# Queries in rows of tokens, squares summed on VectorE, rows turned by fp32 transposes

## The chip, the cores and the metric

One Trainium2 chip, all 8 NeuronCores. Every core computes one half (256 tokens) of one of four sequences. The time is device microseconds of the slowest core for one execution. The engines in the profile are PE (TensorE matmuls), PEld (TensorE weight loads), DVE (VectorE), ACT (ScalarE), POOL (GpSimd) and SP (the DMA queue).

## The reference

Two layers with gates: a state-space mixer and a ternary feed-forward, then a cross-attention and a mixture of experts. The change lies in the cross-attention of the second layer:

```python
q = (hidden_states @ Wq).reshape(B, Sq, H, D)          # H = 16 heads, D = 128
k = (encoder_hidden_states @ Wk).reshape(B, Skv, H, D)
v = (encoder_hidden_states @ Wv).reshape(B, Skv, H, D)
q = rmsnorm(q, gq)      # x * rsqrt(mean(x^2) + 1e-5) * g, over D
k = rmsnorm(k, gk)
scores = einsum('bqhd,bkhd->bhqk', q, k) / sqrt(D)
attn = softmax(scores, axis=-1)
out = einsum('bhqk,bkhd->bqhd', attn, v).reshape(B, Sq, H * D) @ Wo
```

Here `hidden_states` is the layer-normed x (512 wide), and the context has 512 rows of 256.

## The kernel before

Products that need nearly fp32 accuracy are made in three passes of the fp32r type: each operand is split into a rounded part (`hi`, written by ScalarE) and a remainder (`lo`, a subtraction on VectorE or GpSimd), and hi*hi, hi*lo and lo*hi are added in one bank.

The attention works its 16 heads in 8 pairs p (`NP = 8`), heads a = 2p and b = 2p + 1. A core has `TT = 2` tiles of 128 tokens and `ST = 4` tiles of context rows. For a pair:

- `keys(p, m)` projects the context with tokens on the partitions, ScalarE squares the bank (`keys_squares`), VectorE sums (`keys_sums`), GpSimd takes the power -1/2 (`key_norm`), VectorE scales (`keys_normed`), TensorE transposes (`keys_turned`), and the result is split (`key_hi`, `key_lo`).
- `queries(p)` (L1507) gives the queries already turned: features on the partitions, 256 tokens in the columns, two heads in one bank. The weight is the stationary operand. `query_hi` (L813) on ScalarE first squares the bank into `c_qsq`, then rounds the bank into `c_q`. `query_squares` on TensorE (L1522) sums the squares over the partitions, by four products of a 128x128 tile with a column of ones. `query_squares` on VectorE (L1108) scales these sums, and `query_norm` (L545) on GpSimd makes the factors `c_rq` and `c_nrq`. `query_lo` on VectorE takes the remainder.
- `scores(h)` multiplies queries and keys, without the query's norm. That comes in through the scale of the exponential. `maxima(h)` on VectorE takes the row extremes times `c_nrq`, `softmax(h)` on ScalarE the exponentials times `c_rq`, `sums` the reciprocal, `probs` on GpSimd the product, `turn(h)` transposes the probabilities by eight fp32 transposes, `turned_hi` and `turned_lo` split them, `head(h)` multiplies by the values, `head_hi` and `head_lo` split, `output(p)` projects.

The order of every engine is written out by hand, and each engine runs its list in that order, waiting on semaphores. The results of `keys`, `keys_turned`, `queries`, `turn` and `head` take turns in a ring of four PSUM banks (4 to 7). `ring_orders` (L131) lists the order in which TensorE fills them and the order in which VectorE frees them. `ring_free(w)` makes TensorE wait until the content four places before has been freed; `c_free` counts the freed banks in that second order, so a wait for one is a wait for all before it. In the ring the first key bank of pair p + 2 takes the place of the first turned bank of head b.

In the loop over p TensorE does: scores(b), turn(a), queries(p + 1) (for p = 0 already before the loop), keys_turned(p + 1, 0), head(a), turn(b), keys_turned(p + 1, 1), square products (p + 1), keys(p + 2, 0), scores of the next pair's head, head(b), keys(p + 2, 1), output(p). In the last turn of the loop (p = 6) there are no more keys to project. ScalarE before the loop does query_hi(0), softmax(0), the weights of the next pairs, query_hi(1); then in the loop turned_hi(a), softmax(b), query_hi(p + 1), and so on.

Of the kernel before, what the change touches and what calls it, by code (L numbers as in the profile page):

```python
# [130 lines left out]
def ring_orders():  # L131

    keys = [("K", 0, 0), ("K", 0, 1), ("KT", 0, 0), ("KT", 0, 1)], [("K", 1, 0), ("K", 1, 1)]
    rows, queries = [("X", 0), ("X", 1)], [("Q", 0), ("QS", 0), ("Q", 1)]
# [3 lines left out]
    for p in range(NP):  # L138
        a, b, n, m = 2 * p, 2 * p + 1, p + 1 < NP, p + 2 < NP
        if not n:  # L140
# [5 lines left out]
        middle = (([("Q", p + 1)] if p else []) + [("KT", p + 1, 0), ("O", a), ("T", b, 0), ("T", b, 1), ("KT", p + 1, 1),  # L146
                                                  ("QS", p + 1)])
# [23 lines left out]
def build(nc, small_in, x_own, x_gate, ctxT_in, in_wT, xp_w, dtT, ffn_w, down_s, value_w, attn_w, expert_w, out):  # L171
# [82 lines left out]
    c_qsq = ctxT[:, 0, :].rearrange("p (m s) -> p m s", m=2)  # L254
# [4 lines left out]
    c_qms = sb("c_qms", [P, 2 * TT])  # L259
    c_rq = sb("c_rq", [P, 2, 2 * TT])  # L260
    c_nrq = sb("c_nrq", [P, 2, 2 * TT])
    c_nmax = sb("c_nmax", [P, 2, TT])
    c_sum = sb("c_sum", [P, 2, TT])
    c_rsum = sb("c_rsum", [P, 2, TT])
# [52 lines left out]
     c_rq_s, c_nrq_s, c_score, c_nmax_s, c_exp, c_rsum_s, c_prob, c_wo, c_x) = (  # L317
        sem("c_" + s) for s in
        ("const", "ctx_hi", "ctx_lo", "ring", "free", "eps", "ksq", "kss", "rk", "hi", "qsq", "rq", "nrq",
# [72 lines left out]
    for w in RING_LIST:  # L392
        if w[0] in ("KT", "X", "Q", "T", "O"):
            HI[w] = len(HI) + 1
# [24 lines left out]
    with nc.Block() as block:  # L419
# [67 lines left out]
        def _(pool):  # L487
# [45 lines left out]
            for t in range(FT):  # L533
                if t in START_SPLITS and t < FT - 1:
                    pair_lo(pool, *START_SPLITS[t])
                if t == KEYS_AT:

                    pool.wait_ge(c_ctx_lo, 1)
                    for m in range(2):
                        nc.gpsimd.memset(c_ksq[m][:, :, HD:HD + 1], EPS).then_inc(c_eps, 1)  # L540
                if t == KEYS_AT + 1:
# [62 lines left out]
        def _(act):  # L604
# [207 lines left out]

            def query_hi(p):  # L813
                w = ("Q", p)
                act.wait_ge(c_ring, c_done(w))
                if p:
                    act.wait_ge(c_ring, c_done(("QS", p - 1)))
                nc.scalar.activation(c_qsq[:, :, :].rearrange("p m s -> p (m s)"), ring_bank(w)[:, :], ACT.Square
                                     ).then_inc(c_qsq_s, 1)
                need(act, c_score, 2 * p * TT)  # L820
                ring_hi(w, c_q[:, 0].rearrange("p m s -> p (m s)"))

            def softmax(h):
                p, m = divmod(h, 2)
                for j in range(TT):
                    act.wait_ge(c_nmax_s, h * TT + j + 1)
                    if h >= 2:
# [4 lines left out]
                                         scale=c_rq[:, p % 2, m * TT + j:m * TT + j + 1],  # L832
# [24 lines left out]

            query_hi(0)
# [3 lines left out]
            query_hi(1)  # L862
            for p in range(NP - 1):
# [6 lines left out]
                softmax(b)  # L870
                if p:
# [858 lines left out]
```

## Time and profile before

| | |
|---|---|
| median of 3 runs | 403.35 us (403.21 to 408.85) |
| the profiled execution | 403.5 us |
| its span on the slowest core | 401.5 us (cores 397.5 to 401.5) |
| TensorE busy | 364.6 us, 91% |
| VectorE busy | 279.8 us, 70% |
| ScalarE busy | 253.4 us, 63% |
| GpSimd busy | 236.2 us, 59% |
| the stage of the change | about 172 to 318 us of the span |

The difference of 2.0 us between the profiled execution and its span lies around the first and the last instruction. Busy shares are means over stages with different limits. What an instruction is worth is read from the chain of waits of its own stage: the chain goes back from the last instruction, at each step to what released it. A piece in it that stands on another engine's work is time in which nothing else was ready. Matmul records overlap: in the chain a group of TensorE instructions has the time by which it moves the chain on, while the mean of one record is longer than the spacing of two.

### The profile page before, as it was taken

What the parts mean: (1) busy time and instruction counts of PE and PEld (TensorE: products, weight loads), DVE (VectorE), ACT (ScalarE), POOL (GpSimd) and SP (SyncE); (2) the same over time, 40 slices, a digit from 0 to 9 for tenths busy, and PEclk for the clock granted to TensorE, in tenths of its full rate; (3) what the DMA queues carried; (4) which work ended last, traced back from release to release, by engine and by line L of the source; (5) the groups of instructions that cost most, each with busy time, mean ns of one, the idle gap of its engine ahead of it and who ended that gap; (6) DMA issues with size and microseconds to landing.
All of it is one profiled execution on the core that took longest, in us unless ns stands there. A gap on an engine that the chain in (4) does not pass through costs nothing.

```text
span 401.5 us, 6361 instructions; the slowest of 8 cores (397.5 to 401.5 us)
## 1 busy us (share of the span) xinstructions
PE 364.6 (91%) x2320; PEld 314.1 (78%) x2320; DVE 279.8 (70%) x453; ACT 253.4 (63%) x411; POOL 236.2 (59%) x156
## 2 busy tenths in 40 slices
PE   4979888888779999989999999999999799979996
PEld 2347666666569899867899989998997599969895
DVE  1689999999656666865576766767676658852444
ACT  2579999999745566527586876868675463362510
POOL 2027999999740014455686688799664146564550
PEclk9979999999889999989999999999999989989999
DMA  7829910000127764202847212221700032437101
GB/s 187 282 36 271 284 69 2 0 2 0 40 89 244 197 218 132 78 4 62 236 118 213 80 52 80 55 80 51 210 2 1 0 91 70 171 144 267 48 0 54
DMA packets 9454, 42.38 MB, mean 106 GB/s; under 512 B 1008, under 2 KB 1136, under 8 KB 7888
## 3 DMA queue, kind: packets, MB, share of 16 engines
q1 hardware_dynamic: 9424, 41.97, 35.4%
q8 instruction: 19, 0.31, 0.3%
q14 instruction: 11, 0.09, 0.1%
HBM read 41.41 MB, written 0.56 MB: 105 GB/s over the span
## 4 chain that ended last, share of the span: by engine, by line
PE 51%; DVE 23%; issue 12%; POOL 6%; ACT 5%; DMA 3%; SPq 0%; DVEq 0%; ACTq 0%; POOLq 0%
PE bank L376 17%; DVE state L997 9%; PE bank L1634 6%; PE bank L1517 6%; PE bank L1569 5%; PE bank L1440 4%; PE bank L1548 3%; POOL e_w L562 3%; PE bank L1312 2%; DMA f_raw<-ffn_w 2%; DVE u L955 2%; PE bank L1491 2%; ACT e_w L849 1%; PE bank L1451 1%; PE bank L1527 1%
## 5 line engine op out<-in xcount | busy, mean ns | idle before, releaser
L997 DVE TENSOR_TENSOR_SCAN state<-bank,drive 128x512 f32<-128x512 f32 x64 | 73.7, 1208 | 0.2
L514 POOL TENSOR_TENSOR drive<-du,Brow 128x1024 f32<-128x1024 f32 x30 | 69.6, 2390 | 6.7 <-DMA Brow<-B_rows 6.7
L404 POOL TENSOR_TENSOR c_w<-c_raw,c_w 128x1024 fp32r<-128x1024 f32 (+1 forms) x24 | 50.9, 2123 | 32.9 <-ACT c_w L755 32.9
L562 POOL TENSOR_TENSOR e_w<-e_raw,e_w 128x2048 fp32r<-128x2048 f32 (+1 forms) x9 | 40.9, 4542 | 27.7 <-ACT e_w L849 18.6
L1634 PE MATMUL bank<-e_xT,e_w 128*128 128x256 f32 x384 | 50.8, 294 | 2.9 <-POOL e_w L562 2.9
L1634 PEld LDWEIGHTS bank<-e_xT,e_w 128*128 128x128 f32 x384 | 49.7, 202 | 4.3 <-POOL e_w L562 3.9
L665 ACT ACTIVATE bank<-delta,aneg 128x512 f32<-128x512 f32 x64 | 42.8, 690 | 0.0
L1440 PEld LDWEIGHTS bank<-f_xT,f_w 128*128 128x128 f32 x264 | 33.2, 194 | 2.0 <-DVE f_w L411 1.3
L1440 PE MATMUL bank<-f_xT,f_w 128*128 128x256 f32 x264 | 34.1, 286 | 0.5 <-DVE f_w L411 0.3
L557 POOL TENSOR_SCALAR c_p<-c_p,c_rsum 128x512 f32<-128x512 f32 x32 | 22.8, 725 | 17.8 <-DVE c_rsum L1131 17.8
L1371 PE MATMUL bank<-ident,state 128*128 128x128 f32 x128 | 20.3, 283 | 9.4 <-DVE state L997 9.4
L830 ACT ACTIVATE c_p<-bank,c_nmax,c_rq 128x512 f32<-128x512 f32 x32 | 24.6, 781 | 5.5 <-DVE c_p L1124 5.5
L849 ACT ACTIVATE e_w<-e_raw 128x3072 fp32r<-128x3072 f32 (+1 forms) x10 | 22.6, 2258 | 8.7 <-PE bank L376 6.4
L1517 PE MATMUL bank<-c_xT,c_w 128*128 128x256 f32 x192 | 26.5, 297 | 0.1
L1124 DVE TENSOR_SCALAR_CACHE_REDUCE c_p<-bank,c_nrq 128x512 f32<-128x512 f32 x32 | 22.6, 747 | 5.1 <-POOL c_nrq L551 3.0
L530 POOL TENSOR_TENSOR c_rk<-c_kss,minus_half 128x4 f32<-128x4 f32 x16 | 22.0, 1376 | 6.3 <-DVE c_kss L1046 6.3
L1517 PEld LDWEIGHTS bank<-c_xT,c_w 128*128 128x128 f32 x192 | 25.1, 203 | 0.5 <-issue 0.3
L376 PE MATMUL bank<-c_w,c_ctx 128*128 128x256 f32 x192 | 25.2, 281 | 0.0
L376 PE MATMUL bank<-c_k,c_q 128*128 128x512 f32 x96 | 24.9, 394 | 0.2 <-DVE c_q L1059 0.2
L1371 PEld LDWEIGHTS bank<-ident,state 128*128 128x128 f32 x128 | 14.7, 143 | 12.8 <-DVE state L997 12.7
L671 ACT ACTIVATE ysc<-bank,xdT 128x512 f32<-128x512 f32 x30 | 20.5, 682 | 6.6 <-PE bank L1371 6.6
L1355 PE MATMUL bank<-v_w_first,ctx_all 128*128 128x256 f32 x96 | 24.0, 397 | 0.0
(188 smaller groups left out, 801.6 us busy)
## 6 DMA issues: line engine op xcount, KB each, us to landing
e_raw<-expert_w SPq DMA_DIRECT2D x8, 1536.0 KB, 8.0
f_raw<-ffn_w SPq DMA_DIRECT2D x11, 768.0 KB, 5.0
c_raw<-attn_w SPq DMA_DIRECT2D x16, 512.0 KB, 4.4
Brow<-B_rows SPq DMA_DIRECT2D x3, 1024.0 KB, 15.1
c_raw<-attn_w SPq DMA_DIRECT2D x8, 256.0 KB, 4.0
v_w_first<-value_w SPq DMA_DIRECT2D x1, 1536.0 KB, 14.2
xz<-x_gate SPq DMA_DIRECT2D x1, 1024.0 KB, 10.0
Brow<-B_rows SPq DMA_DIRECT2D x2, 512.0 KB, 7.8
```

Source lines behind the costliest of these rows:

```text
L376: i = nc.tensor.matmul(o, a, m, start=(n == 0), stop=(n == len(steps) - 1))
L404: eng.tensor_tensor(c_w[:, p % 2, 1, at:to], c_raw[:, at:to], c_w[:, p % 2, 0, at:to].bitcast(F32), ALU.subtract).then_inc(c_wlo[w], 1)
L514: nc.gpsimd.tensor_tensor(drive[:, n % 2, two], du[:, two, :], bc(Brow[:, n, :].unsqueeze(1), [P, 2, S]), ALU.mult).then_inc(a_drive_pool, 1)
L562: nc.gpsimd.tensor_tensor(e_w[e % E_SPLIT][:, 1, first:last], e_raw[:, e % E_RAW, first:last], e_w[e % E_SPLIT][:, 0, first:last].bitcast( ...
L665: nc.scalar.activation(bank[at % DECAY_BANKS][:, :], delta[:, t, :], ACT.Exp, scale=aneg[:, t * NS + n:t * NS + n + 1]).then_inc(a_decay, 1)
L830: nc.scalar.activation(c_p[:, h % 2, j, :], score_bank(h, j)[:, :], ACT.Exp, bias=c_nmax[:, h % 2, j:j + 1], scale=c_rq[:, p % 2, m * TT + ...
L849: nc.scalar.activation(e_w[e % E_SPLIT][:, 0, first:last], e_raw[:, e % E_RAW, first:last], ACT.Copy).then_inc(e_whi, last - first)
L997: nc.vector.tensor_tensor_scan(state[:, n % 2, t], bank[at % DECAY_BANKS][:, :], drive[:, n % 2, t], 0.0, ALU.mult, ALU.add).then_inc(a_sc ...
L1371: i = nc.tensor.transpose(bank[o][:, t * P:(t + 1) * P], state[:, n % 2, t, T + j * P:T + (j + 1) * P], ident[:, :])
L1440: i = nc.tensor.matmul(bank[4 + 2 * (t % 2) + which][:, 0:T], f_w[:, t % F_SPLIT, w, which, k * P:(k + 1) * P], f_xT[:, v, k, :], start=(n ...
L1517: i = nc.tensor.matmul(o[:, m * T:(m + 1) * T], weight(p, WQ, k * HW + m * HD, HD)[w], c_xT[:, v, k, :], start=(n == 0), stop=(n == len(ST ...
L1634: last = nc.tensor.matmul(bank[4 + 2 * (e % 2) + which][:, i * T:(i + 1) * T], e_w[e % E_SPLIT][:, w, which, k * EI + i * P:k * EI + (i + ...
```

## The change

- `queries(p)` makes the queries in rows of tokens: the tokens (`c_xT`) are the stationary operand, the weights for both heads of the pair (256 columns) move. There are again 2 x 12 products of 256 columns.
- VectorE copies that bank to SBUF (`query_out`, `c_qn`), which frees the bank.
- ScalarE squares the copy (`query_squares`) into `c_qsq`, which has one more column that holds EPS; VectorE sums along the row (`query_sums`). The square products on TensorE and the scaling on VectorE are gone.
- TensorE turns the copy by four fp32 transposes into a bank (`queries_turned`, the ring's entry "QT" in place of "QS"). `query_hi` and `query_lo` split that bank.
- Orders: on TensorE the query transposes stand after `turn(b)` and ahead of `keys_turned(p + 1, 1)`. On ScalarE `query_squares(p + 1)` stands behind `key_hi(p + 1, 0)` (for p = 0 in the old place of `query_hi(1)`, ahead of the loop), and `query_hi(p + 1)` between `turned_hi(b)` and `key_hi(p + 1, 1)`. On VectorE `query_out` stands where `query_lo` stood, `query_lo(p + 1)` between `turned_lo(b)` and `key_lo(p + 1, 1)`, and `query_sums(p + 1)` where the scaling stood.

```diff
-    rows, queries = [("X", 0), ("X", 1)], [("Q", 0), ("QS", 0), ("Q", 1)]
+    rows, queries = [("X", 0), ("X", 1)], [("Q", 0), ("QT", 0), ("Q", 1)]
...
-        middle = (([("Q", p + 1)] if p else []) + [("KT", p + 1, 0), ("O", a), ("T", b, 0), ("T", b, 1), ("KT", p + 1, 1),
-                                                  ("QS", p + 1)])
+        middle = (([("Q", p + 1)] if p else []) + [("KT", p + 1, 0), ("O", a), ("T", b, 0), ("T", b, 1), ("QT", p + 1),
+                                                  ("KT", p + 1, 1)])
...
-                pool.wait_ge(c_free, FREED["QS", p] + 1)
-                nc.gpsimd.tensor_tensor(c_rq[:, p % 2, :], c_qms[:, :], minus_half[:, 0:2 * TT], ALU.pow
+                pool.wait_ge(c_qss_s, p + 1)
+                nc.gpsimd.tensor_tensor(c_rq[:, p % 2, :], c_qss, minus_half[:, 0:2 * TT], ALU.pow
...
+            def query_squares(p):          # ScalarE
+                act.wait_ge(c_free, FREED["Q", p] + 1)
+                need(act, c_qss_s, p)
+                nc.scalar.activation(c_qsq[:, :, 0:HD], c_qn[:, :, :, :].rearrange("p j m d -> p (j m) d"), ACT.Square,
+                                     scale=HD ** -0.5).then_inc(c_qsq_s, 1)
             def query_hi(p):
-                w = ("Q", p)
-                act.wait_ge(c_ring, c_done(w))
-                if p:
-                    act.wait_ge(c_ring, c_done(("QS", p - 1)))
-                nc.scalar.activation(c_qsq[:, :, :].rearrange("p m s -> p (m s)"), ring_bank(w)[:, :], ACT.Square
-                                     ).then_inc(c_qsq_s, 1)
                 need(act, c_score, 2 * p * TT)
-                ring_hi(w, c_q[:, 0].rearrange("p m s -> p (m s)"))
+                ring_hi(("QT", p), c_q[:, 0].rearrange("p m s -> p (m s)"))
...
+            query_squares(0)
             query_hi(0)
             softmax(0)
             pair_hi(1, "O")
             pair_hi(2, "K")
-            query_hi(1)
+            query_squares(1)
...
                 turned_hi(a)
                 softmax(b)
+                key_hi(p + 1, 0)
                 if p:
-                    query_hi(p + 1)
-                key_hi(p + 1, 0)
+                    query_squares(p + 1)
                 head_hi(a)
                 turned_hi(b)
+                query_hi(p + 1)
                 key_hi(p + 1, 1)
...
+            def query_out(p):              # VectorE
+                w = ("Q", p)
+                dve.wait_ge(c_ring, c_done(w))
+                if p:
+                    dve.wait_ge(c_ring, c_done(("QT", p - 1)))
+                    dve.wait_ge(c_qsq_s, p)
+                nc.vector.tensor_copy(c_qn[:, :, :, :].rearrange("p j m d -> p (j m d)"), ring_bank(w)[:, :]
+                                      ).then_inc(c_free, 1)
+            def query_sums(p):
+                dve.wait_ge(c_qsq_s, p + 1)
+                if p == 0:
+                    dve.wait_ge(c_eps, 3)
+                need(dve, c_rq_s, p)
+                nc.vector.reduce_sum(c_qss, c_qsq, AX_X).then_inc(c_qss_s, 1)
...
+            query_out(0)
+            query_sums(0)
             query_lo(0)
-            query_squares(0)
             maxima(0)
             sums(0)
             for p in range(NP - 1):
                 maxima(b)
                 if not p:
-                    query_lo(1)
+                    query_out(1)
                 turned_lo(a)
                 if p:
                     keys_normed(p + 1, 1)
                 sums(b)
                 if p:
-                    query_lo(p + 1)
+                    query_out(p + 1)
                 key_lo(p + 1, 0)
                 head_lo(a)
                 turned_lo(b)
+                query_lo(p + 1)
                 key_lo(p + 1, 1)
-                query_squares(p + 1)
+                query_sums(p + 1)
...
-                for m in range(2):
+                for j in range(TT):
...
-                        i = nc.tensor.matmul(o[:, m * T:(m + 1) * T], weight(p, WQ, k * HW + m * HD, HD)[w], c_xT[:, v, k, :],
-                                             start=(n == 0), stop=(n == len(STEPS) - 1))
+                        i = nc.tensor.matmul(o[:, j * HW:(j + 1) * HW], c_xT[:, v, k, j * P:(j + 1) * P],
+                                             weight(p, WQ, k * HW, HW)[w], start=(n == 0), stop=(n == len(STEPS) - 1))
...
-            def query_squares(p):
-                w = ("QS", p)
-                pe.wait_ge(c_qsq_s, p + 1)
+            def queries_turned(p):
+                w = ("QT", p)
+                pe.wait_ge(c_free, FREED["Q", p] + 1)
                 o = ring_free(w)
                 for m in range(2):
                     for j in range(TT):
-                        t = nc.tensor.matmul(o[:, m * TT + j:m * TT + j + 1], c_qsq[:, m, j * P:(j + 1) * P],
-                                             ones_col[:, :], start=True, stop=True)
+                        t = nc.tensor.transpose(o[:, m * T + j * P:m * T + (j + 1) * P], c_qn[:, j, m, :], ident[:, :])
                 t.then_inc(c_ring, 1)
             def scores(h):
-                pe.wait_ge(c_free, max(FREED["Q", p], FREED["KT", p, m]) + 1)
+                pe.wait_ge(c_free, max(FREED["QT", p], FREED["KT", p, m]) + 1)
...
                 head(a)
                 turn(b)
+                queries_turned(p + 1)
                 keys_turned(p + 1, 1)
-                query_squares(p + 1)
```

## Rows read from the trace of the kernel before

**Rows 1.** Windows, a pair: length; busy (count) PE, PEld, DVE, ACT, POOL; clock; DMA

```profile
211.86:229.54 17.68, 17.68 (x130) 16.48 (x130) 12.45 (x26) 12.94 (x25) 12.85 (x11) 1.00 0.51 145
```

**Rows 2.** Chain of waits, the same pair: start us, us, engine, output, line, count

```profile
222.54 2.88 PE bank L1517 x24
...
227.28 0.87 PE bank L1548 x8
228.16 0.54 PE bank L1491 x4
228.70 0.85 PE bank L1527 x8
```

**Rows 3.** Groups by line and form, whole span: operation, shapes, count | busy us, mean ns

```profile
L1124 DVE TENSOR_SCALAR_CACHE_REDUCE c_p<-bank,c_nrq 128x512 f32<-128x512 f32 x32 | 22.6, 747 | 5.1 <-POOL c_nrq L551 3.0 <-PE bank L376 1.7
...
L1491 PE MATMUL bank<-ident,c_kn 128*128 128x128 f32 x64 | 9.6, 275 | 0.0
...
L1141 DVE SCALAR_TENSOR_TENSOR c_o<-bank,gains,c_o 128x256 fp32r<-128x256 f32 x16 | 7.7, 484 | 6.8 <-ACT c_o L762 6.8
...
L1059 DVE TENSOR_TENSOR c_q<-bank,c_q 128x512 fp32r<-128x512 f32 x8 | 5.5, 690 | 11.6 <-ACT c_q L760 11.6
...
L1046 DVE TENSOR_REDUCE c_kss<-c_ksq 128x4 f32<-128x516 f32 x8 | 5.4, 680 | 0.0
```

**Rows 4.** Timeline, behind `turn(b)` of a pair: start us, us, engine, line, operation

```profile
227.82 1.08 ACT L760 ACTIVATE c_pT<-bank 128x512 fp32r<-128x512 f32 x2
...
228.45 1.29 DVE L1059 TENSOR_TENSOR c_pT<-bank,c_pT 128x512 fp32r<-128x512 f32 x2
...
228.79 0.69 ACT L762 ACTIVATE c_k<-bank,gqk 128x512 fp32r<-128x512 f32 x1
229.38 1.48 PEld L376 LDWEIGHTS bank<-c_w,c_ctx 128*128 128x128 f32 x12
...
230.31 0.15 DVE L1112 TENSOR_SCALAR c_qms<-bank 128x4 f32<-128x4 f32 x1
...
230.79 1.23 PEld L376 LDWEIGHTS bank<-c_k,c_q 128*128 128x128 f32 x6
...
232.34 0.74 DVE L1124 TENSOR_SCALAR_CACHE_REDUCE c_p<-bank,c_nrq 128x512 f32<-128x512 f32 x1
...
234.35 0.77 ACT L830 ACTIVATE c_p<-bank,c_nmax,c_rq 128x512 f32<-128x512 f32 x1
```

**Rows 5.** Chain of waits, start of the stage

```profile
174.41 4.72 PE bank L1517 x24
...
179.15 0.60 ACT ctx_all L818
...
181.01 1.66 PE bank L376 x6
...
188.42 1.65 ACT c_p L830 x4
```

**Rows 6.** Timeline, the second head at the start of the stage

```profile
186.37 0.75 DVE L1124 TENSOR_SCALAR_CACHE_REDUCE c_p<-bank,c_nrq 128x512 f32<-128x512 f32 x1 [1.28 <-PE bank L376]
...
187.47 1.08 ACT L760 ACTIVATE c_pT<-bank 128x512 fp32r<-128x512 f32 x2
...
189.65 0.50 PE L376 MATMUL bank<-c_pT,c_vhi 128*128 128x256 f32 x2 [0.54 <-DVE c_pT L1059]
```

**Rows 7.** Chain of waits, the last queries

```profile
302.29 1.02 POOL c_rq L548
```

**Rows 8.** Windows, ahead of and in the first query products (columns as in rows 1)

```profile
170.95:172.75 1.80, 0.00 (x1) 0.03 (x1) 1.14 (x7) 0.60 (x1) 1.09 (x2) 1.00 0.00 0
...
176.00:178.20 2.20, 2.20 (x12) 2.20 (x12) 1.52 (x3) 0.00 (x0) 1.89 (x2) 0.50 0.00 0
```

**Rows 9.** Timeline, pair p = 5

```profile
279.78 1.36 POOL L557 TENSOR_SCALAR c_p<-c_p,c_rsum 128x512 f32<-128x512 f32 x2
...
281.25 0.86 PEld L1548 LDWEIGHTS bank<-ident,c_p 128*128 128x128 f32 x8 [0.93 <-DVE c_k L1064]
```

More of the change, by code:

```diff
@@ L258, in build @@
     c_rk = sb("c_rk", [P, ST * 2])
-    c_qms = sb("c_qms", [P, 2 * TT])
+    c_qsq = sb("c_qsq", [P, 2 * TT * (HD + 1)])[:, :].rearrange("p (j d) -> p j d", d=HD + 1)
     c_rq = sb("c_rq", [P, 2, 2 * TT])
     c_nrq = sb("c_nrq", [P, 2, 2 * TT])
-    c_nmax = sb("c_nmax", [P, 2, TT])
-    c_sum = sb("c_sum", [P, 2, TT])
-    c_rsum = sb("c_rsum", [P, 2, TT])
+    c_rows = sb("c_rows", [P, 4, 2 * TT])
+    c_nmax, c_sum, c_rsum = (c_rows[:, i, :].rearrange("p (a j) -> p a j", a=2) for i in range(3))
+    c_qss = c_rows[:, 3, :]
     sb = Plan(nc, first, middle)
@@ L316, in build @@
     (c_const, c_ctx_hi, c_ctx_lo, c_ring, c_free, c_eps, c_ksq_s, c_kss_s, c_rk_s, c_hi, c_qsq_s,
-     c_rq_s, c_nrq_s, c_score, c_nmax_s, c_exp, c_rsum_s, c_prob, c_wo, c_x) = (
+     c_qss_s, c_rq_s, c_nrq_s, c_score, c_nmax_s, c_exp, c_rsum_s, c_prob, c_wo, c_x) = (
         sem("c_" + s) for s in
-        ("const", "ctx_hi", "ctx_lo", "ring", "free", "eps", "ksq", "kss", "rk", "hi", "qsq", "rq", "nrq",
+        ("const", "ctx_hi", "ctx_lo", "ring", "free", "eps", "ksq", "kss", "rk", "hi", "qsq", "qss", "rq", "nrq",
          "score", "nmax", "exp", "rsum", "prob", "wo", "x"))
@@ L392, in build @@
     for w in RING_LIST:
-        if w[0] in ("KT", "X", "Q", "T", "O"):
+        if w[0] in ("KT", "X", "QT", "T", "O"):
             HI[w] = len(HI) + 1
@@ L540, in _ @@
                         nc.gpsimd.memset(c_ksq[m][:, :, HD:HD + 1], EPS).then_inc(c_eps, 1)
+                    nc.gpsimd.memset(c_qsq[:, :, HD:HD + 1], EPS).then_inc(c_eps, 1)
                 if t == KEYS_AT + 1:
@@ L1101, in _ @@
                         key_lo(0, m)
+            def query_out(p):
[12 more added lines that the diff above has]
+                nc.vector.reduce_sum(c_qss, c_qsq, AX_X).then_inc(c_qss_s, 1)
             def query_lo(p):
                 hi, lo = (c_q[:, h].rearrange("p m s -> p (m s)") for h in range(2))
-                ring_lo(("Q", p), lo, hi)
-            def query_squares(p):
-                w = ("QS", p)
-                dve.wait_ge(c_ring, c_done(w))
-                need(dve, c_rq_s, p)
-                nc.vector.tensor_scalar(c_qms[:, :], ring_bank(w)[:, 0:2 * TT], 1.0 / HD, EPS, ALU.mult, ALU.add
-                                        ).then_inc(c_free, 1)
+                ring_lo(("QT", p), lo, hi)
             def maxima(h):
@@ L1516, in queries @@
                             pe.wait_ge(*((c_free, FREED["X", k // 2] + 1) if v else (c_hi, HI["X", k // 2])))
-                        i = nc.tensor.matmul(o[:, m * T:(m + 1) * T], weight(p, WQ, k * HW + m * HD, HD)[w], c_xT[:, v, k, :],
-                                             start=(n == 0), stop=(n == len(STEPS) - 1))
+                        i = nc.tensor.matmul(o[:, j * HW:(j + 1) * HW], c_xT[:, v, k, j * P:(j + 1) * P],
+                                             weight(p, WQ, k * HW, HW)[w], start=(n == 0), stop=(n == len(STEPS) - 1))
                 i.then_inc(c_ring, 1)
-            def query_squares(p):
-                w = ("QS", p)
-                pe.wait_ge(c_qsq_s, p + 1)
+            def queries_turned(p):
+                w = ("QT", p)
+                pe.wait_ge(c_free, FREED["Q", p] + 1)
                 o = ring_free(w)
@@ L1583, in _ @@
             residual(0)
-            query_squares(0)
+            queries_turned(0)
             scores(0)
```

6 lines of the change are left out of this document (3 added, 3 removed).

## The prediction

> **What bounds the kernel now.** I read the page first for the shape of the span, then the stage that the change touches: the attention of layer 1, which works its 16 heads in 8 pairs p, heads a = 2p and b = 2p + 1. The table by windows shows one pair of the steady part [rows 1]: 17.68 us, TensorE busy in all of it, VectorE in 12.45, ScalarE in 12.94, GpSimd in 12.85, granted clock 1.00 (the 2.4 GHz level). The chain of waits for the same pair [rows 2] has no engine but TensorE in it. So there a TensorE instruction costs its spacing, and the others' work is free as long as it arrives in time. That isn't so at the two ends. The chain at the start of the stage [rows 5] and at its end [rows 7] passes from engine to engine, since nothing else is ready for TensorE. I therefore cost the change three times: in the steady pairs, at the start (p = 0), at the end (the last pair's queries).
>
> **What is removed and added, for each pair.** The 24 query products stay 24, now with tokens as the stationary operand: 2.88 us before [rows 2], the same columns after, so nothing. TensorE loses the four square products, 0.85 us on the chain, and gets four transposes; four transposes of the keys in the same place took 0.54 us, and the eight of `turn` 0.87 us, so 0.44 more when they follow other transposes [rows 2]. That is 0.41 us less TensorE work per pair.
>
> One transpose record lasts 275 ns [rows 3], but the eight of `turn` fit in 0.87 us, 0.11 us apart: the records overlap. The Trainium skill ("TensorE: Matmul & The Clock Gate", Part 4: PE-mode transpose) gives about 275 ns for a transpose in a kernel. The record agrees; added up as a cost it would make four transposes 1.10 us and the change 0.25 us dearer per pair instead of 0.41 cheaper, and the sum below would end about 2.5 us higher over six pairs. The spacing in the chain decides, and I keep 0.44.
>
> VectorE loses the 0.15 us scaling of the sums [rows 4] and gains a copy of a 128x512 bank and a reduction of 128x516. The reduction is already there for the keys, 0.68 us [rows 3]. The copy has no row; a half-width operation from the bank takes 0.48 and a full-width one with an accumulator 0.75 [rows 3], and I take 0.68, that of the full-width query remainder out of the same bank, which it most resembles. So VectorE gets 12.45 + 0.68 + 0.68 - 0.15 = 13.66 us of 17.68. ScalarE keeps its square and its rounded copy, only in other places. GpSimd keeps its power and sign; one more small memset lies in the stage before, where GpSimd waits.
>
> **The steady pairs.** What matters is the moved work: `query_hi` and `query_lo` now stand behind `turn(b)`, and the next scores wait for them (they waited for results of long before). By rows 4: ScalarE rounds the two turned banks from 227.82 for 1.08 us, and its next instruction starts at 228.79. That slot now belongs to `query_hi`; the query transposes end about 228.16 + 0.44, with 0.1 to 0.2 for the semaphore, so it starts on time and ends near 229.40. VectorE takes the two remainders from 228.45 for 1.29 us; its third instruction starts near 229.70 and ends at 230.40. Scores of the next head may start at about 230.5. TensorE gets there so: key projections need the bank of the first turned remainder, free at 228.45 + 0.64 = 229.09, plus 0.1; they started at 229.38, and now at about 229.2, not 0.41 earlier. The scores then start 0.17 earlier than 230.79, at 230.62, 0.1 after `query_lo` allows them. So a steady pair gains 0.17 us, for the six pairs that project more keys: **-1.0**. The cover is thin: any lateness over 0.1 us on that path turns the gain into a stall.
>
> The norm factors come later: the reduction ends at about 231.7 where the small scaling, from 230.31 for 0.15, ended at 230.46, so with GpSimd's 1.01 + 0.2 and its gaps the factors are there at about 233.15 and `maxima` starts at 233.3 instead of 232.34. The first maximum is then ready at about 234.1, and the exponentials started at 234.35 anyway [rows 4], held by the head projection of ScalarE. This costs nothing; without those 0.25 us every later probability moves. Behind the later power on GpSimd stand the query weights' remainder (2.4 us), the key norms and the probabilities: the weights are needed a pair later, the key norm comes about 0.45 us late to VectorE, and VectorE has idle time for it.
> In one pair there is no cover: at p = 5 GpSimd also splits an expert's weights and its probabilities, from 279.78 for 1.36 us, already release `turn(b)` at 281.25 [rows 9]. Key norms late by 0.45 us move all of that: **+0.45**.
>
> **The start.** Before: square from 179.15, then rounding and remainder, scores at 181.01 [rows 5]. After: copy 179.17 to 179.8; four transposes behind the residual, to 180.5; square beside them; rounded queries 180.55 to 181.15; reduction to 181.23; remainder to 181.9; scores at 181.95. That is 0.94 later, and so is the second head's scores. Its `maxima` started at 186.37 [rows 6] and now starts at 187.31, and on VectorE `query_out(1)` stands behind it: two maxima of 0.75 us [rows 3] with some overlap keep VectorE 1.35 us, so the copy runs 188.66 to 189.3. ScalarE's `query_squares(1)` waits for that copy, and behind it in ScalarE's order stand `turned_hi(0)` and `softmax(1)`. So the square runs 189.37 to 190.0, the turned banks start at 189.87 in place of 187.47 [rows 6], and the exponentials at 190.82 in place of 188.42 [rows 5]. Their sums, the probabilities and `turn(1)` follow in a chain without slack: **+2.4**, of which 0.94 is the longer path to the first scores and about 1.45 the new place of ScalarE behind VectorE.
>
> **The end.** The last queries have no key projections behind them to hide under. The power started at 302.29, right behind the scaling [rows 7]. Now query remainder (0.6 of spacing) stands ahead of the key remainder, and a 0.68 us reduction in place of the small scaling: the key remainder moves by 0.60, the end of the sums by 0.60 + 0.53 = 1.13. The chain goes on through factors, maxima, exponentials and probabilities: **+1.15**. The scores wait for `query_lo` at 302.1, 1.0 later than before, inside that.
>
> **Sum** against the profiled execution's own 403.5 us: +2.4 - 1.0 + 0.45 + 1.15 = +3.0, so 406.5; its time is 0.15 over the median of 403.35, hence 406.4.
>
> **Rivals.**
> 1. *Clock at the start.* At the start TensorE waited 0.54 us for the first turned remainders and began the head products at 189.65 [rows 6]. Now the work ahead of that wait ends 0.94 later and the remainders come 2.4 later, so it waits 0.54 + 2.4 - 0.94 = 2.0 us there, and again before `turn(1)`. A wait of 1.80 us (170.95 to 172.75) followed by thin transposes stood ahead of a fall of the granted clock to 0.50, the 1.2 GHz level, from 176.00 to 178.20 [rows 8]. There the query products took 4.72 us [rows 5] where 2.88 are usual, so such a fall costs 1.8: 408.2. Against it: at the start of the pairs, dense products lie right ahead of the first wait and between the two. The Trainium skill ("TensorE: Matmul & The Clock Gate", Part 4) adds that transposes don't count as activity for the gate; by that, more transposes make the fall likelier. A steady pair [rows 1] holds 24 transposes (16 of probabilities, 8 of keys) at clock 1.00, so by the trace only waits are dangerous.
> 2. *The saving is kept.* If the turned remainder comes a little sooner than I read, the pairs gain the full 0.41: -2.5 in place of -1.0, and with p = 5 unhurt and the copy at 0.48 us: about 403.4 to 404.5, no visible change. For it: the transposes come forward. Against: bank and remainder chain start with `turn(b)`, which doesn't move.
> 3. *VectorE's work falls on the path* (the other side of 2%). If the steady scores wait for the whole of VectorE's extra 1.21 us, because in-order waits (`query_out` for queries, `query_sums` for the square) push `query_lo` back, each of six pairs ends 1.05 later than before: +6.3 and the +4.0 of start, p = 5 and end, 413.7. It exceeds 2% (8.1 us) from (8.1 - 4.0) / 6 = 0.68 us per pair. For it: the cover is 0.1 us. Against: VectorE is idle 5.2 us of a pair, and the copy falls in the place where it waited for ScalarE's rounding (11.6 us over the eight pairs [rows 3]).
> 4. *Faster by more than 2%* would need 1.3 us a pair, three times what TensorE saves; nothing shows that.
>
> **How the numbers follow.** My forecast has 0.55, rival 1 0.15 (within 2% too), rival 2 0.14, rival 3 0.12 (slower), rival 4 0.02, something else within 2% 0.02. About 2% is what a measurement here can tell from no change. Faster 0.02, same 0.55 + 0.15 + 0.14 + 0.02 = 0.86, slower 0.12. The range goes down to 403.0 (rival 2 with the short copy) and up to 410.3: rival 1's 408.2 and 0.35 us of stall in each of six pairs.
>
> **What would show it.** A steady pair of 17.5 us with only TensorE in its chain; key projections waiting on a turned remainder; four query transposes at 0.11 us spacing; at the start ScalarE idle before `query_squares(1)` until VectorE's copy, and `turn(1)` 2.4 us later against the stage's first query product; at the end 1.15 us more from the last turned remainder to the factors. Steady pairs of 18.5 us or more, with score products waiting for the query remainder, would prove rival 3; a clock row below 1.00 between 190 and 200 us, rival 1. I am wrong if the copy or the reduction takes much over 0.75 us or if the scores wait on something that I took as early.

## The result, and the profile after

| | before | after |
|---|---|---|
| median of 21 runs each, in turn on the same chips | 403.86 us | 407.98 us |
| ratio after to before | | 1.0092, 95% interval 1.0077 to 1.0107 |
| the profiled execution | 403.5 us | 407.9 us |
| its span on the slowest core | 401.5 us | 405.8 us (cores 398.1 to 405.8) |
| first residual product of the stage to its row statistics | 138.3 us (cores 138.05 to 138.5) | 141.5 us (cores 141.45 to 141.9) |

The kernel became slower by 0.9%: 3.7 us of 403.86, with 3.1 to 4.3 inside the interval. The ratio is taken from the fast executions of both kernels alone, so it gives 3.7 us where the medians of all executions differ by 4.1. That is under 2%, but the interval leaves out no change at all. The forecast was 3.0 us.

The last line of the table is the measure that the rest of this part goes by. The whole span of after varies between cores by 7.7 us, the stage by 0.4; the granted clock is 1.00 in all eight cores from 184 to 320 us and varies elsewhere. The mean of the stage over the eight cores is 138.3 us before and 141.6 after. I cut the stage into pieces. **Start**: from the first product with the residual to the first transpose of `turn(1)`. **p = 0**: from there to the first key projections, which open a long block of 42 products in the chain of waits. **p = 1 to 5**: from each such block to the next. **End**: from the block of p = 5 to the row statistics.

| us | start | p = 0 | 1 | 2 | 3 | 4 | 5 | end | stage |
|---|---|---|---|---|---|---|---|---|---|
| before, core 7 | 12.92 | 2.29 | 17.70 | 17.68 | 17.68 | 17.79 | 18.56 | 33.67 | 138.29 |
| after, core 4 | 15.37 | 2.19 | 17.56 | 17.51 | 17.52 | 17.55 | 18.78 | 35.01 | 141.49 |

The busy times of the whole span, from the page of after:

```profile
PE 362.4 (89%) x2288; PEld 311.6 (77%) x2288; DVE 287.9 (71%) x461; ACT 253.6 (62%) x411; POOL 236.2 (58%) x157
```

TensorE works 2.2 us less than before and VectorE 8.1 us more, and the kernel is slower. The totals can't say why. The steady pair can, by the table by windows (columns as in [rows 1]):

```profile
213.99:231.50 17.51, 17.37 (x124) 15.99 (x125) 13.53 (x27) 12.95 (x26) 12.83 (x11) 1.00 0.44 159
```

It is 0.17 us shorter than in [rows 1]. The chain of waits of the same pair is no longer TensorE's alone:

```profile
224.75 2.88 PE bank L1533 x24
...
229.59 0.39 ACT c_o L763
...
230.03 0.61 ACT c_pT L761
...
230.66 0.70 DVE c_pT L1063
...
231.50 1.60 PE bank L376 x12
```

Against [rows 2]: the square products are gone, the query products still take 2.88, and the key projections (231.50) wait for `turned_lo(b)`, which frees their bank. That remainder waits for ScalarE, which rounds the turned probabilities (230.03) only behind the result of head(a), `c_o` (229.59). The timeline of the same place shows who is in time:

```profile
230.03 1.08 ACT L761 ACTIVATE c_pT<-bank 128x512 fp32r<-128x512 f32 x2
...
230.21 0.60 PE L1543 MATMUL bank<-ident,ctx_all 128*128 128x128 f32 x4
...
231.00 0.61 ACT L761 ACTIVATE c_q<-bank 128x512 fp32r<-128x512 f32 x1
231.47 1.44 PEld L376 LDWEIGHTS bank<-c_w,c_ctx 128*128 128x128 f32 x12 [0.35 <-issue]
...
231.87 0.68 DVE L1063 TENSOR_TENSOR c_q<-bank,c_q 128x512 fp32r<-128x512 f32 x1
...
232.83 1.23 PEld L376 LDWEIGHTS bank<-c_k,c_q 128*128 128x128 f32 x6
```

Counted from ScalarE's first rounding of the turned banks, the key projections start at +1.44 (before +1.56, [rows 4]) and the scores at +2.80 (before +2.97).

The start, in the chain of waits of after:

```profile
179.07 0.70 DVE ctx_all L1115
...
181.88 1.66 PE bank L376 x6
...
187.91 0.76 DVE c_p L1138 x3
188.67 0.61 DVE ctx_all L1115
...
189.30 0.04 ACT c_qsq L818
...
189.84 1.07 ACT c_pT L761 x2
```

and its timeline, in brackets how long each had been idle and for what:

```profile
189.30 0.63 ACT L818 ACTIVATE c_qsq<-ctx_all 128x512 f32<-128x512 f32 x1 [2.43 <-DVE ctx_all L1115]
...
191.79 0.51 PE L376 MATMUL bank<-c_pT,c_vhi 128*128 128x256 f32 x2 [1.82 <-DVE c_pT L1063]
```

`ctx_all` at L1115 is the copy `c_qn`, which lies in that buffer. The end, in the chain of waits of after:

```profile
301.54 0.61 ACT c_pT L761
...
302.17 1.29 DVE c_pT L1063 x2
...
303.97 0.74 DVE c_k L1068
304.71 0.61 DVE c_rows L1123
...
305.39 1.02 POOL c_rq L549
```

From the rounding of the turned banks to GpSimd's power it is 305.39 - 301.54 = 3.85 us. In the chain of waits of before the same rounding is

```profile
299.56 0.61 ACT c_pT L760
```

and the power stands at 302.29 [rows 7]: 2.73 us.

### The profile page after: what moved, and what is told of

Its sections match the earlier page's. It is cut to its first block, busy times and chain, and to the rows that moved or that the text cites. A ratio compares the mean times of both kernels' runs of the same rounds, so it can differ in the third digit from the quotient of the medians.

```text
span 405.8 us, 6314 instructions; the slowest of 8 cores (398.1 to 405.8 us)
## 1 busy us (share of the span) xinstructions
PE 362.4 (89%) x2288; PEld 311.6 (77%) x2288; DVE 287.9 (71%) x461; ACT 253.6 (62%) x411; POOL 236.2 (58%) x157
## 4 chain that ended last, share of the span: by engine, by line
PE 52%; DVE 24%; ACT 9%; issue 8%; POOL 5%; DMA 1%; DVEq 0%; SPq 0%; ACTq 0%; POOLq 0%
PE bank L376 18%; DVE state L1001 9%; PE bank L1649 6%; PE bank L1456 6%; PE bank L1533 6%; PE bank L1584 5%; POOL e_w L563 3%; PE bank L1328 2%; PE bank L1563 2%; ACT bank L666 2%; PE bank L1467 2%; DVE c_pT L1063 2%; DVE u L959 2%; PE bank L365 1%; ACT c_pT L761 1%
## 5 line engine op out<-in xcount | busy, mean ns | idle before, releaser
L1001 DVE TENSOR_TENSOR_SCAN state<-bank,drive 128x512 f32<-128x512 f32 x64 | 72.5, 1201 | 1.3 <-ACT bank L666 1.3
L1649 PE MATMUL bank<-e_xT,e_w 128*128 128x256 f32 x384 | 51.8, 298 | 2.9 <-POOL e_w L563 2.9
L1456 PEld LDWEIGHTS bank<-f_xT,f_w 128*128 128x128 f32 x264 | 34.6, 202 | 1.8 <-DVE f_w L411 1.0
L1456 PE MATMUL bank<-f_xT,f_w 128*128 128x256 f32 x264 | 35.4, 294 | 0.2
L558 POOL TENSOR_SCALAR c_p<-c_p,c_rows 128x512 f32<-128x512 f32 x32 | 22.8, 728 | 12.9 <-DVE c_rows L1145 12.9
L832 ACT ACTIVATE c_p<-bank,c_rows,c_rq 128x512 f32<-128x512 f32 x32 | 24.6, 779 | 5.8 <-DVE c_p L1138 5.8
L1533 PE MATMUL bank<-c_w,c_xT 128*128 128x256 f32 x192 | 26.0, 294 | 0.0
L376 PEld LDWEIGHTS bank<-c_w,c_ctx 128*128 128x128 f32 x192 | 23.4, 188 | 2.5 <-issue 2.3
L1533 PEld LDWEIGHTS bank<-c_w,c_xT 128*128 128x128 f32 x192 | 24.7, 199 | 0.3 <-issue 0.2
L376 PE MATMUL bank<-c_pT,c_vhi 128*128 128x256 f32 x120 | 22.8, 288 | 2.1 <-DVE c_pT L1063 2.1
```

The costliest lines, as they stand in the source:

```text
L376: i = nc.tensor.matmul(o, a, m, start=(n == 0), stop=(n == len(steps) - 1))
L558: nc.gpsimd.tensor_scalar(c_p[:, h % 2, j, :], c_p[:, h % 2, j, :], c_rsum[:, h % 2, j:j + 1], 1.0, ALU.mult, ALU.mult).then_inc(c_prob, 1)
L832: nc.scalar.activation(c_p[:, h % 2, j, :], score_bank(h, j)[:, :], ACT.Exp, bias=c_nmax[:, h % 2, j:j + 1], scale=c_rq[:, p % 2, j * 2 + ...
L1001: nc.vector.tensor_tensor_scan(state[:, n % 2, t], bank[at % DECAY_BANKS][:, :], drive[:, n % 2, t], 0.0, ALU.mult, ALU.add).then_inc(a_sc ...
L1456: i = nc.tensor.matmul(bank[4 + 2 * (t % 2) + which][:, 0:T], f_w[:, t % F_SPLIT, w, which, k * P:(k + 1) * P], f_xT[:, v, k, :], start=(n ...
L1533: i = nc.tensor.matmul(o[:, j * HW:(j + 1) * HW], c_xT[:, v, k, j * P:(j + 1) * P], weight(p, WQ, k * HW, HW)[w], start=(n == 0), stop=(n ...
```

## The experiments

Theory: three separate losses or gains, at three places. The start is late because ScalarE's square of the second queries stands behind VectorE's copy. The pairs keep only 0.17 of 0.41 us, because TensorE waits there for a bank and not for its own work. The end is late because VectorE's list grew. Rivals: transposes cost their full record, and VectorE's added work binds in every pair.

On the chip of the first four runs, cores 0 to 3 had a lower mean granted clock in every kernel (0.93 to 0.96), so the stages of those four are read from cores 4 to 7.

**1. The copy ahead of the maxima.** One exchange on VectorE, at p = 0.

```diff
-                maxima(b)
                 if not p:
                     query_out(1)
+                maxima(b)
```

> VectorE copies the second pair's queries ahead of the maxima of head 1 instead of behind them, at the start of the stage alone. My theory: 1.45 us of the start's loss is ScalarE standing behind that copy. From the end of the first query products to the first transpose of head 1's probabilities it was 12.74 us before the change and 15.19 after it; here 13.7, so 1.45 us less than after, and 1.0072 instead of 1.0092 of the time before in percent terms about +0.55%. ScalarE's second square then starts right behind its weight roundings, not at 189.3. Rival: the loss at the start is the longer path to the first scores, repeated through TensorE's order; then the distance stays at 15.2 or gains 0.3 at most, because the copy ahead of the maxima delays them.

Start 13.8 to 14.1 us in place of 15.3 to 15.6: 1.5 us back. Pairs and end as in after. Here the rounding of the turned banks no longer stands behind the copy (chain of waits, core 5):

```profile
186.93 0.89 ACT c_pT L761 x2
```

So the new place of ScalarE behind VectorE cost 1.5 us. What is left is 0.9 to 1.2 us, and the first scores of after are 0.95 late, counted from the first residual product (181.88 - 178.87, before 181.01 - 178.95). The theory of the start holds.

**2. The query transposes ahead of `turn(b)`, in all pairs.** They move on TensorE, ScalarE, VectorE and in the ring.

```diff
-        middle = (([("Q", p + 1)] if p else []) + [("KT", p + 1, 0), ("O", a), ("T", b, 0), ("T", b, 1), ("QT", p + 1),
+        middle = (([("Q", p + 1)] if p else []) + [("KT", p + 1, 0), ("O", a), ("QT", p + 1), ("T", b, 0), ("T", b, 1),
                                                   ("KT", p + 1, 1)])
...
+                    query_hi(p + 1)
                 turned_hi(b)
-                query_hi(p + 1)
...
+                    query_lo(p + 1)
                 turned_lo(b)
-                query_lo(p + 1)
...
+                    queries_turned(p + 1)
                 turn(b)
-                queries_turned(p + 1)
```

The lines are written out here; in the kernel of this run they stand under conditions that are always true.

> Query transposes, their rounding and remainder stand ahead of turn(b) on all three engines and in the ring, in every pair, so the key projections' bank no longer follows the turned probabilities. My theory: TensorE saves 0.41 us per pair and lost 0.24 of it to the wait for that bank; a steady pair goes from 17.51 to about 17.27 us, and at the end the scores no longer wait for the query remainder, so about 0.5 us less there: 2 us less than after in all, near +0.4% over before. Rival (a transpose costs its 275 ns record, so nothing was hidden): a steady pair stays at 17.5 us or gets longer. Rival (other engines set 17.5 us too): 17.4 to 17.5, with a new engine in the chain.

On core 4 the pairs p = 1 to 4 stayed at 17.42 to 17.55: the expected 17.27 did not come. The chain of waits (core 4) shows why:

```profile
227.31 0.39 ACT c_o L764
...
227.75 0.61 ACT c_q L762
...
228.38 0.70 DVE c_q L1067
...
229.22 5.83 PE bank L377 x42
```

The key projections take the bank four places back in the ring, and that is now the bank of the query remainder. It is ready just as late, because ScalarE rounds the queries behind `head_hi(a)`, where it had rounded the turned bank. The wait changed its name. At the two places where the probabilities, and so `turn(b)`, are late themselves it did help, which fits that: the first key projections came 1.50 us behind `turn(1)` (2.19 in after), and p = 4 and 5 together took 35.6 to 35.7 in place of 36.3. So the stage became 1.6 us shorter or a little more, near the 2 us expected, but by other pieces than the steady pairs that were to give most of it.

**3. Four more query transposes in pairs 1 to 6.**

```diff
-                for m in range(2):
+                for m in [0, 1, 0, 1] if 0 < p < NP - 1 else range(2):
```

> The four query transposes are issued twice in pairs 1 to 6 (same result). My theory: 0.44 us more TensorE work, of which 0.23 to 0.25 falls into the wait for the key projections' bank, so a steady pair is 17.7 us, 0.2 more than the 17.51 after the change, 1.2 us in all. Rival (275 ns each, not overlapped): 0.85 to 1.1 us more per pair, 18.4 us or more, 5 to 6.6 us in all.

The long blocks in the chain of waits (core 4):

```profile
228.63 0.87 PE bank L1543 x8
...
229.94 5.73 PE bank L376 x42
...
247.60 5.73 PE bank L376 x42
```

17.66 us a pair, against 17.51 to 17.56 in after: +0.1, where +0.2 was expected. Over the pairs p = 1 to 3 the mean is 17.62 on cores 4 to 7, beside 17.57 on the eight cores of after. Four transposes at their record of 274 ns would have been +1.10 less a cover of 0.3 at most. The eight query transposes now stand in the chain, with 0.87 us or 0.11 each. So transposes in this stage cost their spacing, and most of the added 0.44 us is hidden in the wait for the bank. At p = 0 less is hidden: 2.37 us in place of 2.19.

**4. A second reduction on VectorE in pairs 1 to 6**, into columns that nothing reads.

```diff
                 need(dve, c_rq_s, p)
+                if 0 < p < NP - 1:
+                    nc.vector.reduce_sum(part("alog")[:, 4 * p:4 * p + 4], c_qsq, AX_X)
                 nc.vector.reduce_sum(c_qss, c_qsq, AX_X).then_inc(c_qss_s, 1)
```

> VectorE's new reduction is issued twice in pairs 1 to 6 (the second result goes unused), 0.6 us more VectorE work ahead of the norm factors. My theory: TensorE sets the pair, the maxima start 0.6 later, the exponentials about 0.4 later, and the slack ahead of the next transposes of probabilities takes it: a steady pair stays within 17.5 to 17.7 us. Rival (VectorE's work is on the path): each pair gets 0.6 us longer, 18.1 us, 3.6 us in all.

The long blocks in the chain (core 4):

```profile
229.18 5.78 PE bank L376 x42
...
246.70 5.82 PE bank L376 x42
...
265.94 0.60 DVE small L1124
```

The steady pairs of this core stay at 17.52 to 17.54 with 0.68 us more on VectorE. p = 4 and 5 together take 36.9 in place of 36.3. So rival 3 is out: VectorE has the room, except where GpSimd has none. There the added reduction (`small`, 265.94) stands in the chain with a spacing of 0.60 us, GpSimd's whole list follows it without a wait, and all 0.60 comes through.

**5. The changed kernel again**, on another chip, beside runs 6, 7 and 9.

> The changed kernel unchanged, as the measure for the others on this chip: +0.9% over before; from the first residual product to the first row statistics after the stage 141.5 us against 138.3.

Start 15.3 to 15.65, p = 1 to 4 at 17.51 to 17.66 each, end 34.8 to 35.0: the same stage. Ratio to before 1.011 (1.007 to 1.015). The groups by line and form give the durations that had no row before:

```profile
L1115 DVE COPY ctx_all<-bank 128x512 f32<-128x512 f32 x8 | 5.5, 690 | 2.7 <-PE bank L1533 2.7
L1123 DVE TENSOR_REDUCE c_rows<-c_qsq 128x4 f32<-128x516 f32 x8 | 5.4, 680 | 0.7 <-ACT c_qsq L818 0.7
...
L1543 PE MATMUL bank<-ident,ctx_all 128*128 128x128 f32 x32 | 4.9, 274 | 0.2 <-DVE ctx_all L1115 0.2
```

**6. Query transposes ahead of `turn(b)` for the last pair alone** (the edit of run 2 under `if p == NP - 2`).

> Query transposes with rounding and remainder ahead of turn(b) in the last pair only. My theory: at the end of the stage the scores no longer wait for the query remainder, but the chain goes through the key remainder and the sums of squares, which stay where they are, so the end (last chain of 42 products to the row statistics, 33.65 before, 34.95 after) gains 0.2 at most: 34.75; the steady pairs stay at 17.5. Rival: the query remainder ahead of the scores is what makes the end late, then the end returns to about 33.9.

End 34.85 to 35.0: nothing gained. The sums still come behind both remainders. (Run 2, with this order in every pair, had 34.6 to 34.75. Its block of p = 5 is 5.59 to 5.67 us long, here it is 5.78 to 5.91, so most of that gain lies inside that block.)

**7. The sums early.** `query_sums` moves ahead on VectorE, `query_lo` stays.

```diff
                 key_lo(p + 1, 0)
+                query_sums(p + 1)
                 head_lo(a)
                 turned_lo(b)
                 query_lo(p + 1)
                 key_lo(p + 1, 1)
-                query_sums(p + 1)
```

> VectorE's reduction of the squares stands right behind key_lo(p + 1, 0), ahead of head_lo(a), some 3.5 us earlier. My theory: the end loses its 0.53 us of longer sums and the key remainder ahead of it: 34.95 becomes 33.9 or less, where the scores are now the later input; pair p = 5, late by GpSimd's late factors, loses its 0.4 us (two last pairs 36.3 becomes 35.8); steady pairs stay at 17.5, since their factors were hidden. Rival (the later remainder of the queries, not the norm, makes end and p = 5 late): both keep their lengths.

End 34.6 to 34.8, where 33.9 or less was expected; p = 4 and 5 together shorter by 0.2, where 0.4 was expected. The factors are early now, and the chain of waits (core 4) has moved over to the scores:

```profile
299.28 1.29 DVE c_pT L1063 x2
300.57 0.61 DVE c_q L1063
...
301.22 3.79 PE bank L376 x21
```

**8. Both for the last pair**: runs 6 and 7 together.

> The early reduction together with the query transposes ahead of turn(b) in the last pair; alone the first brought the end from 34.9 to 34.65 us and the second left it at 34.9. My theory: the end has two inputs that are each about 1 us late, the norm factors and the scores behind the query remainder, so only both together help: the end becomes 33.7 to 34.1. Rival (one leg counts and the rest of the end's loss is elsewhere, in the bank order or ScalarE): 34.5 or more.

End 33.4 to 33.6, 1.4 us less than in after and 0.2 less than before in the mean. (Core 2 is left out of the stage and of p = 0 here: its granted clock was 0.89 from 190 to 220 us, and its stage took 142.6.) Chain of waits (core 4), where TensorE now goes from the key transposes straight into the products:

```profile
300.92 0.60 PE bank L1514 x4
...
301.52 3.80 PE bank L377 x21
```

Two legs (inputs of the same step that come by different ways) were late by about 1 us each: sums to factors, and query remainder to scores. Removing one alone gave 0.0 and 0.2, removing both 1.4.

**9. An order made for the new work.** Both key transposes first, then head(a), query transposes, `turn(b)`; the splits in the same order; square and sums behind them; and the copy of run 1.

```diff
-        middle = (([("Q", p + 1)] if p else []) + [("KT", p + 1, 0), ("O", a), ("T", b, 0), ("T", b, 1), ("QT", p + 1),
-                                                  ("KT", p + 1, 1)])
+        middle = (([("Q", p + 1)] if p else []) + [("KT", p + 1, 0), ("KT", p + 1, 1), ("O", a), ("QT", p + 1),
+                                                  ("T", b, 0), ("T", b, 1)])
...
                 key_hi(p + 1, 0)
-                if p:
-                    query_squares(p + 1)
+                key_hi(p + 1, 1)
                 head_hi(a)
-                turned_hi(b)
                 query_hi(p + 1)
-                key_hi(p + 1, 1)
+                turned_hi(b)
+                if p:
+                    query_squares(p + 1)
...
                 keys_turned(p + 1, 0)
+                keys_turned(p + 1, 1)
...
                 head(a)
-                turn(b)
                 queries_turned(p + 1)
-                keys_turned(p + 1, 1)
+                turn(b)
```

> Both key transposes behind the query products, then head(a), query transposes, turn(b), key projections; the copy ahead of the maxima at the start; the squares behind the turned banks. The key projections' bank now follows head(a)'s remainder, which is early. My theory: with that wait gone a steady pair takes TensorE's own 17.27 us; start 13.8 in place of 15.4, stage near 137.3 against 138.3 before and 141.5 after: 0.2 to 0.3% faster than before, 1% faster than after. Rival (another engine sets a pair to 17.5 us, or transposes cost more than their spacing): pairs stay at 17.5, stage near 139.

Pairs of 17.19 to 17.34, start 13.8 to 14.1, p = 4 and 5 together 34.9 to 35.1, stage 136.4 to 136.85. The chain of waits of a pair (core 4) has only TensorE in it again:

```profile
222.71 0.87 PE bank L1507 x8
223.59 1.44 PE bank L376 x12
225.02 0.44 PE bank L1543 x4
225.46 0.87 PE bank L1563 x8
226.33 0.76 PE bank L376 x5
```

and TensorE is busy in all of the pair between the blocks at 209.00 and 226.33, by the table by windows of core 4:

```profile
209.00:226.33 17.33, 17.33 (x125) 16.12 (x125) 13.59 (x27) 12.85 (x25) 12.84 (x11) 1.00 0.48 144
```

That is 0.35 us less than in [rows 1]. Over the eight cores the pairs p = 1 to 3 have a mean of 17.26 us, beside 17.71 before and 17.57 in after: the whole 0.41 that TensorE saves is kept. The stage is shorter than the 137.3 expected. Part of that is p = 0, 1.15 us in place of 2.19: both key transposes and the query transposes now lie ahead of `turn(1)`, which is late there anyway. Against before, the stage still loses 1 us at the start and 1 at the end, and gains it back at p = 0, in the pairs and at p = 5. The whole kernel took 401.65 us beside 403.86: ratio 0.9955 (0.9934 to 0.9977).

**10. The same, with square and sums early** in p = 4 and p = 6 (`early = p in (4, NP - 2)`).

> keys_first, with square and reduction of the queries ahead of head(a)'s rounding and remainder in the loop turns p = 4 and p = 6. My theory: the factors come 2 us earlier there, so pairs 4 and 5 together lose up to 0.4 us of 35.0 and the end up to 0.6 of 34.7; stage 136.7 becomes near 136: 0.6% faster than before. Rival: the chain at p = 5 and at the end hangs on other inputs (GpSimd's list, the query remainder), then both keep their lengths, and ScalarE's square ahead of head(a)'s rounding costs 0.3 us.

End 34.0 in place of 34.7. p = 4 and 5 are unchanged, where 0.4 less was expected: the chain of waits (core 4) still goes through GpSimd there, whose list between two calls of `probs` is full:

```profile
267.99 1.94 POOL c_rk L530
269.94 2.37 POOL e_w L416
272.31 2.35 POOL c_w L404
```

Stage 135.6 to 136.2. The kernel took 399.5 us beside 404.9: ratio 0.9901 (0.9867 to 0.9935). This is faster than both kernels.

Start, p = 4 and 5 together, end, the stage, and the median time beside that of before on the same chip:

| run | start | 4 and 5 | end | stage | us / before |
|---|---|---|---|---|---|
| before | 12.9 | 36.2 to 36.4 | 33.7 | 138.3 | |
| after | 15.3 to 15.6 | 36.3 to 36.4 | 34.8 to 35.0 | 141.5 to 141.9 | 407.98 / 403.86 |
| 1 copy ahead | 13.8 to 14.1 | 36.3 to 36.4 | 34.9 | 139.8 to 140.4 | 409.2 / 407.8 |
| 2 turned first | 15.35 to 15.65 | 35.6 to 35.7 | 34.6 to 34.75 | 139.75 to 140.0 | 409.5 / 407.8 |
| 3 double turn | 15.4 | 36.4 to 36.55 | 34.7 to 34.8 | 141.7 to 142.1 | 413.6 / 407.8 |
| 4 double sum | 15.35 to 15.64 | 36.9 | 34.85 to 35.0 | 141.95 to 142.4 | 410.6 / 407.8 |
| 5 after again | 15.3 to 15.65 | 36.3 | 34.8 to 35.0 | 141.2 to 141.9 | 407.6 / 403.9 |
| 6 turned first, last pair | 15.4 to 15.7 | 36.3 to 36.4 | 34.85 to 35.0 | 141.3 to 141.8 | 406.3 / 403.9 |
| 7 sums early | 15.35 | 36.1 to 36.2 | 34.6 to 34.8 | 141.0 to 141.3 | 407.1 / 403.9 |
| 8 both, last pair | 15.3 to 15.7 | 36.1 to 36.2 | 33.4 to 33.6 | 139.75 to 140.3 | 404.1 / 404.9 |
| 9 keys first | 13.8 to 14.1 | 34.9 to 35.1 | 34.7 to 34.8 | 136.4 to 136.85 | 401.65 / 403.9 |
| 10 keys first, sums | 13.8 to 14.1 | 34.9 to 35.05 | 34.0 to 34.1 | 135.6 to 136.2 | 399.5 / 404.9 |

The whole times of runs 1 to 4 are from the chip with the lower clock, where differences under some 3 us between them carry little; runs 6, 7 and 8 have one execution each. There the stages decide.

## Why the prediction held, step by step, and where a step missed

It said +3.0; the stage shows +3.2 on the two cores of the table, +3.3 in the mean of eight, and the whole time +3.7 (3.1 to 4.3). 407.98 us lies in the range of 403.0 to 410.3, and "within 2%" came out.

- **Costs of the operations.** Copy 690 ns (0.68 taken), reduction 680 (0.68), query products 2.88 (2.88). Four transposes were costed at their spacing, 0.44; the record has 274 ns. The record is in the rows of run 5, and keys_first shows 0.44 as their part of the chain. The doubled transposes settle it: +0.1 us a pair. The Trainium skill ("TensorE: Matmul & The Clock Gate", Part 4: PE-mode transpose) gives about 275 ns for a transpose in a kernel. The record here agrees, 274 ns; what the chain pays for each of a group is 0.11 us.
- **Start, +2.4: measured +2.45.** The second copy started at 188.67 (188.66 said) and the turned banks were rounded at 189.84 (189.87 said), in a stage that begins 0.08 earlier in this trace. Run 1 shows the two parts, 1.5 and 0.9 to 1.2 (said 1.45 and 0.94). On three cores the start is +2.7. There VectorE is still scaling keys when the first query products end, and the first copy comes 0.49 us behind the first residual product (core 2) in place of 0.20.
- **Steady pairs, -0.17 each: -0.10 to -0.24.** p = 0 to 4 give -0.10, -0.14, -0.17, -0.16, -0.24, in all -0.81 where five times 0.17 is -0.85. The reason given was the right one, a bank that comes free with `turned_lo(b)`. But one sign did not come: the prediction expected only TensorE in the chain of such a pair, and a wait for `turned_lo(b)` puts ScalarE and VectorE in it. The cover of 0.1 us for `query_lo` held, since VectorE takes it at 231.87 right behind the turned remainders, and the scores start 0.28 after its end. Runs 2 and 9 show the limit from the other side: swapping the two transposes only renames the wait, bringing the keys ahead of the head takes it away.
- **Slack behind the norm factors, 0.25 us: there was more.** The prediction held that anything beyond 0.25 moves every later probability. In run 4 the exponentials start 6.78 us behind the rounding of the turned banks (6.36 in after), and the next `turn(a)` still starts 11.21 us behind it, as in after. This miss cost nothing here.
- **p = 5, +0.28 (its own -0.17 and +0.45): +0.22.** The size is nearly right, in part by luck, as the path is another. The forecast let key norms be late by 0.45 us and move everything. In the traces it is GpSimd's power for the row factors that is late, and GpSimd's own list passes it on. GpSimd's timeline in before, where the piece p = 5 starts at 265.01:

```profile
266.00 1.01 POOL L548 TENSOR_TENSOR c_rq<-c_qms,minus_half 128x4 f32<-128x4 f32 x1 [0.47 <-DVE c_qms L1112]
...
271.76 1.37 POOL L557 TENSOR_SCALAR c_p<-c_p,c_rsum 128x512 f32<-128x512 f32 x2 [1.11 <-DVE c_rsum L1131]
```

and in after, where it starts at 266.57:

```profile
268.95 1.02 POOL L549 TENSOR_TENSOR c_rq<-c_rows,minus_half 128x4 f32<-128x4 f32 x1 [1.61 <-DVE c_rows L1123]
...
273.60 1.37 POOL L558 TENSOR_SCALAR c_p<-c_p,c_rows 128x512 f32<-128x512 f32 x2
```

Counted from these starts, the power is 1.39 us late (2.38 after 0.99). The 1.11 us for which GpSimd waited in before swallows most of that, and its probabilities are 0.28 late. `turn(b)` starts 0.31 late, not 0.45, and from it to the key projections it takes 2.20 in place of 2.29, as at p = 0. In run 4 no such wait is left, so there all 0.60 comes through. Run 7, which makes the power early, gives the 0.2 back.
- **End, +1.15: +1.34.** The place that was costed measures 3.85 - 2.73 = +1.12, with the key remainder 0.60 late and the sums 0.53 more, as said. The other 0.2 (0.15 in the mean of eight cores, whose end is +1.28) lies ahead of it: from the last block to the rounding of the turned banks it is 16.04 to 16.19 us, in before 15.94 to 15.99. The block itself has 5.78 to 5.91 in place of 5.69 to 5.73. In run 2, where the query remainder comes first, it had 5.59 to 5.67, which points to the scores in it waiting for that remainder; no run tests this alone. The prediction said that the late scores lie "inside that", and that is so, but it left out what follows: there are two legs of nearly the same lateness. Runs 6, 7 and 8 show them, and the expectation of run 7 failed on it.
- **Sum.** -0.6 of pairs with p = 5 (said -0.55), +2.45 and +1.34 make +3.2. The 0.5 that is missing to the 3.7 of the whole time lies inside its interval (3.1 to 4.3); where it falls is not shown.

The rivals. Clock at the start: TensorE did wait, 1.82 us (2.0 said) on each of the eight cores and 0.73 again before `turn(1)`, and the granted clock stayed at 1.00:

```profile
190.00:194.00 4.00, 1.70 (x12) 1.50 (x12) 2.20 (x4) 3.47 (x8) 1.28 (x2) 1.00 0.57 177
```

(The table by windows of after, columns as in [rows 1].) So a wait of this length did not bring the fall that stands in [rows 8]. The prediction had dense products right ahead of this wait. The trace has twelve transposes there and then two residual products of 512 columns (188.95 to 189.97), and the products of head(0) behind it; in [rows 8] transposes stood behind the wait. Which of these differences decides is not tested. The saving kept (rival 2) is what runs 9 and 10 make of it, but not this order. VectorE on the path (rival 3) is out by run 4.

## What to carry to other kernels

A cheaper instruction on the busiest engine pays only as far as the buffer behind it comes free in time: look up which release it waits for, and reorder until the chain is that engine's alone, as keys_first did (0.41 us saved by the work, 0.17 seen, all of it after the reorder). In engines that run their list in order, price a moved operation by what is queued behind it, and let what follows use up its own waits first: a power 1.39 us late moved the transposes at p = 5 by 0.31. One copy two instructions too late cost 1.5 us once, more than the six pairs gained. Where removing one late leg gives nothing, look for a second of the same lateness before giving the theory up.

## What was not expected of the hardware

- Four fp32 transposes more in a pair moved it by 0.1 us, although each has a record of 274 ns; eight in a row move the chain on by 0.87 us.
- A TensorE wait of 1.82 us between two residual products and the products of a head left the granted clock at 1.00 in all eight cores.
- The spans of the cores of one execution differ by 7.7 us (398.1 to 405.8) with the stage alike to 0.4 us; mean granted clocks are 0.982 and 0.966 at the two ends. A difference of 3 us is better read from a stage at clock 1.00 than from spans.
